# Routing map of a mixture of experts: fp32 one-hot pairs, owners on 12 partitions, and the shared expert split around the map

**Profiler page.** The page is one execution under the profiler, slowest core; times in us unless marked ns, Lnnn a source line. Parts: engine busy times, 40 slices in busy tenths (PEclk is TensorE's granted clock), DMA queues, the critical chain, the costliest instruction groups (busy, mean ns, idle before and its releaser), DMA issues.

```text
span 606.8 us, 10098 instructions
## 1 busy us (share of the span) xinstructions
PE 436.1 (72%) x2636; PEld 338.3 (56%) x2637; DVE 338.3 (56%) x970; ACT 276.6 (46%) x666; POOL 350.5 (58%) x420
## 2 busy tenths in 40 slices
PE   0667888988887766799635689787888888799200
PEld 0225555655665643465524578677677777699100
DVE  5487999899878425912981233333433433355273
ACT  1455786787775334245202233332333332345385
POOL 4436798798657332157507566566566566544294
PEclk9976999999997896799857588999998899999755
DMA  4492010010011015030002344444444454453572
GB/s 135 121 369 76 2 35 18 17 35 17 17 36 36 1 35 171 5 130 1 0 0 78 113 172 147 170 168 150 159 180 148 154 184 147 167 194 132 149 201 83
DMA packets 45021, 62.97 MB, mean 104 GB/s; under 512 B 5964, under 2 KB 27980, under 8 KB 44984
## 3 DMA queue, kind: packets, MB, share of 16 engines
q1 hardware_dynamic: 40184, 52.71, 25.2%
q0 software_dynamic: 4800, 9.84, 5.7%
HBM read 21.82 MB, written 9.11 MB: 51 GB/s over the span
## 4 chain that ended last, share of the span: by engine, by line
PE 33%; another core or an unknown queue 8%; DVE 5%; issue 5%; DMA 3%; SPq 3%; POOL 2%; ACT 2%; DVEq 0%; ACTq 0%; POOLq 0%
PE bank L1319 16%; PE bank L1337 8%; PE bank L1274 3%; PE bank L1282 3%; DMA bias_rows<-bpart 1%; DVE oh_lane L1090 1%; PE bank L1311 1%; DVE actT L1126 1%; SPq L890 1%; SPq L889 1%; PE bank L1266 1%; SPq L873 1%; ACT ash L1229 1%; DMA out<-ash 1%
## 5 line engine op out<-in xcount | busy, mean ns | idle before, releaser
L1319 PE MATMUL bank<-xT,w 128*128 128x128 f32 x900 | 134.8, 296 | 18.3 <-issue 10.4
L1319 PEld LDWEIGHTS bank<-xT,w 128*128 128x128 f32 x900 | 117.2, 203 | 27.7 <-issue 15.2
L1126 DVE SCALAR_TENSOR_TENSOR actT<-bank,tile_bias,gl 128x128 f32<-128x128 f32 x225 | 70.2, 347 | 101.9 <-PE bank L1319 67.9
L954 POOL DMA_INDIRECT routed_rows<-yo,row_out x75 | 74.0, 986 | 79.9 <-DVE yo L1132 71.0
L1210 ACT ACTIVATE gl<-bank,tile_bias 128x128 f32<-128x128 f32 x225 | 69.8, 367 | 69.1 <-PE bank L1319 49.5
L949 POOL DMA_INDIRECT xg<-token_table,row_in x75 | 72.7, 970 | 37.9 <-issue 22.6
L1337 PE MATMUL bank<-we_sb,actT 128*128 x450 | 68.7, 291 | 19.8 <-DVE yo L1132 15.9
L1337 PEld LDWEIGHTS bank<-we_sb,actT 128*128 128x128 f32 x450 | 59.1, 200 | 26.2 <-issue 26.1
L1204 ACT ACTIVATE xT<-bank 128x128 f32<-128x128 f32 x75 | 21.1, 282 | 106.2 <-remote 68.6
L1132 DVE COPY yo<-bank 128x128 f32<-128x128 f32 x75 | 21.8, 291 | 54.8 <-remote 23.4
L962 POOL TENSOR_TENSOR ash<-ash,gsh 128x512 f32<-128x512 f32 x16 | 22.0, 1395 | 29.7 <-ACT ash L1184 29.7
(11 more groups left out here) (190 smaller groups left out, 863.9 us busy)
## 6 DMA issues: line engine op xcount, KB each, us to landing
w<-we_sb SPq DMA_DIRECT2D x75, 384.0 KB
we_sb<-we SPq DMA_DIRECT2D x1, 4608.0 KB
x_all<-x SPq DMA_DIRECT2D x8, 256.0 KB, 2.8
token_table<-xnc SPq DMA_DIRECT2D x8, 256.0 KB, 2.3
xnT_all<-xnTc SPq DMA_DIRECT2D x8, 256.0 KB, 2.3
x_all<-routed_rows SPq DMA_DIRECT2D x8, 256.0 KB, 4.6
xnT_all<-routed_rows SPq DMA_DIRECT2D x8, 256.0 KB, 5.2
out<-ash SPq DMA_DIRECT2D x8, 256.0 KB, 2.3
```

What stands on the lines that cost most here:

```text
L954: ng.indirect_dma_start(routed, bass.IndirectOffsetOnAxis(ap=row_out[:, n:n + 1], axis=0), yo[n % U][:, :], None).then_inc(scattered[n % U ...
L1126: nv.scalar_tensor_tensor(actT[n % UA][:, at], ps_a[j][:, 0:P], tile_bias[:, j, n:n + 1], gl[n % 2][:, at], ALU.add, ALU.mult).then_inc(s2 ...
L1319: return nt.matmul(to[:, 0:P], w1[m][:, off:off + P], xT[m][:, :], start=True, stop=True)
```

**Old kernel.**

- time, median of 3 runs: 606.44 us (604.23 to 609.81)
- the profiled execution's own time: 608.48 us
- its span in the profile: 606.8 us
- TensorE busy (matmul / weight load): 436.1 us (72%) / 338.3 us (56%)
- VectorE busy: 338.3 us (56%)
- ScalarE busy: 276.6 us (46%)
- GpSimd busy: 350.5 us (58%)
- mean DMA rate: 104 GB/s

**Reference program.**

```python
x = _layernorm(x + attn(x))                 # layer norms, time mixing, WKV scan, channel mixing
ys = _geglu(xf @ Ws1 + bs1) @ Ws2 + bs2     # shared expert, hidden width 256
logits = (xf @ Wr + br) / TAU
top_val, top_idx = jax.lax.top_k(logits, 2)
top_w = jax.nn.softmax(top_val, axis=-1)
h = jnp.einsum('nd,edh->enh', xf, We1) + be1[:, None, :]      # 12 experts, hidden width 384
yE = jnp.einsum('enh,ehd->end', _geglu(h), We2) + be2[:, None, :]
yr = jnp.einsum('end,ne->nd', yE, w)        # w: the two weights per token, else 0
x = _layernorm(x + ys + yr)
```

**Change tried.** The map takes one fp32 pair per column: a one-hot lane (128 wide) and a one-hot tile scaled by the entry's number plus one (75 of 76 columns used), each made by one `tensor_scalar` with per-partition scalars, and one narrow fp32 matmul. Tile owners are found on 12 partitions, one per expert, and TensorE folds them to one row; the packed word has one part. Three shared chunks stay ahead of the map on TensorE; five stand behind it, and for these VectorE does bias and gating and adds the result into `x_all`. The normed rows are written in place into `x_all` and `xnT_all` and the relay tiles, the DMA of the transposed rows and the load of `xn_all` are gone. There are 25 gather buffers (in `x0_all`) instead of 15. The loops of the first block, of the shared expert, of the map and of TensorE's tiles are unrolled.

```diff
-    UX = 3 * U
+    UX = 5 * U
...
-            for i in range(DEPTH):
-                run(i)
-            with eng.Fori(DEPTH, CH) as i:
-                run(i)
-            for i in range(CH, CH + DEPTH):
+            for i in range(CH + DEPTH):
                 run(i)
...
-                sp.dma_start(table_v[:, ds(c * CT, CT), :], xnc[:, :, :]).then_inc(s["table_written"], 16)
-                sp.wait_ge(s["xnT_ready"], c + 1)
-                sp.dma_start(xnT_all[:, ds(c * W, W)], xnTc[:, :]).then_inc(s["xnT_kept"], 16)
+                sp.dma_start(table_v[:, ds(c * CT, CT), :], x_all[:, ds(c * CT, CT), :]).then_inc(s["table_written"], 16)
...
-                apply("3", xnc, x3c).then_inc(s["xn_ready"], 1)
+                apply("3", x_all[:, ds(c * CT, CT), :], x3c).then_inc(s["xn_ready"], 1)
...
-                na.activation(xnTc[:, :], pT[:, :], ACT.Copy).then_inc(s["xnT_ready"], 1)
+                na.activation(xnT_all[:, ds(c * W, W)], pT[:, :], ACT.Copy).then_inc(s["xnT_ready"], 1)
...
-            sp.dma_start(xn_all[:, :, :], table_v).then_inc(s2["xn_loaded"], 16)
...
             shared_act(0)
-            g.wait_ge(s2["xn_loaded"], 16)
-            with g.Fori(1, CH - 2) as c:
+            for c in range(1, EARLY):
                 shared_act(c)
                 shared_add(c - 1)
...
-            shared_add(CH - 1)
+            shared_add(EARLY - 1)
...
-            routed_by(nv.tensor_tensor(before[:, :, :], cumt[0:1, :].unsqueeze(1).to_broadcast([1, TILES, E]),
-                                       lane_f[0:1, 0:TILES].unsqueeze(2).to_broadcast([1, TILES, E]), ALU.is_le))
-            routed_by(nv.tensor_reduce(owner_f[:, :], before[:, :, :], AX.X, ALU.add))
...
+            def map_batch(q):
+                b = q % 2
+                after2(v, "map_used", q - 1)
+                for j in range(JB):
+                    at = q * JB + j
+                    nv.tensor_scalar(oh_lane[b][:, j, :], lane_f[:, :], lane_j[:, at:at + 1], None, ALU.is_equal)
+                    last = nv.tensor_scalar(tile_val[b][:, j, :], lane_f[:, 0:TILES + 1], tile_j[:, at:at + 1],
+                                            entry[:, at:at + 1], ALU.is_equal, ALU.mult)
+                last.then_inc(s2["tiles_ready"], 1)
+
+            map_batch(0)
+
+            nv.tensor_tensor(edge_on[:, :, :], edge_of[0:E, :, :], ident[0:E, 0:E].unsqueeze(1).to_broadcast([E, 2, E]), ALU.mult)
+            routed_by(nv.tensor_scalar(tile_no[:, :], lane_f[0:E, 0:TILES], 1.0, cumt[0:E, E - 1:E], ALU.add, ALU.min))
+            routed_by(nv.tensor_reduce(edge_at[:, :], edge_on[:, :, :], AX.X, ALU.add))
+            routed_by(nv.tensor_scalar(beyond[:, :], tile_no[:, :], edge_at[:, 0:1], None, ALU.is_gt))
+            nv.scalar_tensor_tensor(of_expert[:, :], tile_no[:, :], edge_at[:, 1:2], beyond[:, :], ALU.is_le,
+                                    ALU.mult).then_inc(s2["of_expert_ready"], 1)
+
+            map_batch(1)
...
+            routed_by(nv.tensor_reduce(packed_f[:, :], owner_at[:, :, :], AX.X, ALU.add))
+            nv.tensor_copy(packed[:, :], packed_f[:, :]).then_inc(s2["owner_ready"], 1)
+
+            nv.tensor_scalar(pad_f[:, :], lane_f[:, 0:TILES], float(P), pad_at[:, 0:1], ALU.mult, ALU.add)
+            for q in range(2, NQ):
+                map_batch(q)
...
+            def shared_late(c):
+                for j in range(HS):
+                    v.wait_ge(s2["sh_up"], c * HS + j + 1)
+                    v.wait_ge(s2["sh_gelu"], c * HS + j + 1)
+                    if j == 0:
+                        v.wait_ge(s2["sh_out"], c)
+                    nv.scalar_tensor_tensor(ash[:, j, :], sh_ps[j][:, :], col(BS1 + j), gsh[:, j, :], ALU.add,
+                                            ALU.mult).then_inc(s2["sh_late"], 1)
+
+            def shared_sum(c):
+                v.wait_ge(s2["sh_out"], c + 1)
+                v.wait_ge(s["table_written"], CH * 16)
+                at = slice(c * CT, (c + 1) * CT)
+                nv.tensor_tensor(x_all[:, at, :], x_all[:, at, :], sh_y[:, :].rearrange("p (n c) -> p n c", c=C),
+                                 ALU.add).then_inc(s2["sh_summed"], 1)
...
-                    last = nt.matmul(ps_map[:, 0:2 * TILES], oh_lane[b][:, j, :],
-                                     tile_val[b][:, j, :, :].rearrange("p a n -> p (a n)"),
...
+                    last = nt.matmul(ps_map[:, 0:TILES], oh_lane[b][:, j, :], tile_val[b][:, j, 0:TILES],
+                                     start=q == 0 and j == 0, stop=q == NQ - 1 and j == JB - 1)
...
-            for c in range(2, LEAD):
+            for c in range(2, EARLY):
                 shared_in(c)
                 shared_out(c - 1)
...
-            shared_in(LEAD)
-            shared_out(LEAD - 1)
+            shared_out(EARLY - 1)
+            map_batch(0)
             spread_owner()
-            shared_in(CH - 1)
-            shared_out(CH - 2)
+            map_batch(1)
             bias_of_tiles()
-            pair(0)
+            for q in range(2, NQ):
+                map_batch(q)
+            shared_in(EARLY)
+            for c in range(EARLY + 1, CH):
+                shared_in(c)
+                shared_out(c - 1)
             shared_out(CH - 1)
-            with t.Fori(1, NQ // 2 - 1) as h:
-                pair(h)
-            pair(NQ // 2 - 1)
...
-            group(0)
-            with t.Fori(1, LAST) as r:
-                group(r)
-            e_end = group(LAST)
-            second(UA - 1, TILES - 1, e_end)
+            for r in range(TILES // UX):
+                e_end = group(r)
+            second((TILES - 1) % UA, TILES - 1, e_end)
```

More of the change, by code:

```diff
@@ L178, in build @@
         ntl = sb("ntl", [P, E])
-        cumt = sb("cumt", [P, E])
+        edge_of = sb("edge_of", [P, 2, E])
+        first, cumt = edge_of[:, 0, :], edge_of[:, 1, :]
+        edge_on = sb("edge_on", [E, 2, E])
+        edge_at = sb("edge_at", [E, 2])
+        tile_no = sb("tile_no", [E, TILES])
+        beyond = sb("beyond", [E, TILES])
         start = sb("start", [P, E])
@@ L191, in build @@
         SPAN = U + 1
-        LOW = 4
-        assert LOW * BITS < 24 and (SPAN - LOW) * BITS < 24 and SPAN * BITS < 32
+        assert SPAN * BITS <= 24
         places = sb("places", [1, SPAN])
         owner_at = sb("owner_at", [1, GROUPS, SPAN])
-        part_of = [sb(f"part_of{n}", [1, GROUPS]) for n in range(2)]
-        part_int = [sb(f"part_int{n}", [1, GROUPS], I32) for n in range(2)]
+        packed_f = sb("packed_f", [1, GROUPS])
         packed = sb("packed", [1, GROUPS], I32)
[L199 to L203, removed]
+        oh_lane = [sb(f"oh_lane{b}", [P, JB, P]) for b in range(2)]
+        tile_val = [sb(f"tile_val{b}", [P, JB, TILES + 1]) for b in range(2)]
         row_pad = sb("row_pad", [P, TILES])
@@ L209, in build @@
         ash = sb("ash", [P, HS, W])
+        ysh = sb("ysh", [P, CT, C])
         routing_buffers = ExitStack()
@@ L223, in build @@
         more = scratch("more", [P, E, NT])
-        before = scratch("before", [1, TILES, E])
         routing_buffers.close()
-        xg = [sb(f"xg{m}", [P, C]) for m in range(UX)]
+        xg = [x0_all[:, m, :] for m in range(UX)]
         xT = [sb(f"xT{m}", [P, P]) for m in range(U)]
@@ L344, in prepare @@
                 v.wait_ge(s["iotas"], 1)
-                nv.tensor_copy(lane_bf[:, :], lane_i[:, :])
                 nv.tensor_copy(lane_f[:, :], lane_i[:, :])
                 nv.tensor_copy(part_f[:, :], part_i[:, :])
-                nv.tensor_copy(left_bf[:, :], left_i[:, :])
+                nv.tensor_scalar(pad_at[:, :], part_i[:, :], SLOTS + 1, None, ALU.add)
+                nv.tensor_copy(entry[:, :], left_i[:, :])
                 nv.tensor_copy(thr_f[:, :], thr_i[:, :])
@@ L756, in router @@
                 for n in range(CT):
-                    last = nt.matmul(pT[:, n * E:(n + 1) * E], xnTc[:, n * P:(n + 1) * P], wrt_sb[:, :],
+                    last = nt.matmul(pT[:, n * E:(n + 1) * E], xnT_all[:, c * W + n * P:c * W + (n + 1) * P], wrt_sb[:, :],
                                      start=True, stop=True)
@@ L837, in build @@
         s2 = {}
-        for n in ("route prefix_ready totals_ready fall_exp gap_ready rows_zero rows_moved shared_rows_moved xn_loaded "
+        for n in ("route prefix_ready totals_ready fall_exp gap_ready rows_zero rows_moved shared_rows_moved "
                   "tiles_step tiles_ready map_used rows_step owner_known owner_spread of_expert_ready bias_psum bias_ready owner_ready "
-                  "sh_gate sh_up sh_gelu sh_raw sh_act sh_out sh_taken sh_added "
+                  "sh_gate sh_up sh_gelu sh_raw sh_act sh_late sh_out sh_taken sh_added sh_summed "
                   "rows_ready xT_psum xT_ready gate_ready up_ready gelu_ready act_ready y_ready yo_ready "
@@ L905, in _ @@
                 sp.wait_ge(stored[b], CH // 2 * 16)
-        def tiles(eng, group):
-            group(0)
-            with eng.Fori(1, LAST) as r:
-                group(r)
```

(149 more changed lines are left out.)

52 lines of the change are left out of this document (14 added, 38 removed).

**Predicted.** It took VectorE's wait and map, then its four operations a tile, as the limits. Gains of 9 us (earlier tiles), 10 (first tiles), 5 (last tiles) and 6 (unrolled code) sum to 30 us: 576 us, range 556 to 595.

**After the run.** The edit cost 0.68% of the run time.

The changed kernel took 612.30 us (median; 608.68 to 615.32) against 608.37 us for the kernel before in the same comparison: a ratio of 1.0068, 95% interval 1.0049 to 1.0087. It is slower by 0.7%, where 30 us of gain were forecast. The profiled execution took 610.32 us, with a span of 608.6 us.

What follows compares the result with a forecast made beforehand.

Steps and rivals of the forecast that it cites:

- about 10 us back at the start: First stretch of the tile stage: with 25 gathers issued under the shared chunks, about 10 us is won.
- Row numbers at 281 us: Map on VectorE: started at about 252 us, 23.5 us for 64 columns plus 5 us owner steps; rows 36 us earlier.
- The five shared chunks: Shared-expert chunks behind the map on TensorE: 6 to 7 us each, 30 to 35 us for five, before the tiles.
- the 313 us forecast: Start of the tile stage, after the late shared chunks: about 313 us instead of 322, 9 us won.
- Fewer gathers among the tiles: End of the tile stage: the last 25 tiles are free of gathers instead of 15, 5 us more won.
- Straight code: Unrolled code in place of loops: may give some 6 us.
- The prediction's way to end slower: Unrolled code starves TensorE half a microsecond per tile, narrow operations do not overlap, start gains lost: 618 us; slower 0.05.

**Why the prediction was wrong.**

**The main cause.** The change is slower because its 25 gathers, issued back to back, lie over the five shared-expert chunks behind the map, and TensorE's semaphore increments are held (they arrive late) while the gathers run. VectorE stood 21.27 us before the gating of one chunk, for an increment whose matmul had started at 307.58 us and which was recorded at 325.995 us. With 5 gathers ahead instead of 25 the first tile was turned (transposed on TensorE, the start of the tiles) at 325.7 us instead of 345.1 us, and the kernel took 605.1 us instead of 612.3 us. With all 25 but a 0.65 us fill between them it was turned at 323.3 us, and the kernel took 595.3 us: 2.4% under the kernel before (ratio 0.976, interval 0.9729 to 0.979), where the change as given is 0.7% over it.

**The step that failed.** The prediction said that "with 25 gathers issued under the shared chunks I expect about 10 us back at the start", and took the five shared chunks at their own price of 30 to 35 us. So it let gathers and chunks overlap at no cost. The overlap cost 22 us: from the row numbers (the end of the map, when the gathers can start) to the first turn 54.7 us passed with 25 gathers ahead, 32.6 us with 5. The 10 us did come back: from the first turn to the first result copy 7.0 us passed instead of 19.6 us. But they were not won, they were moved. What the first tiles had paid for was not GpSimd's being late with its scatters, as I read it (GpSimd itself waited 3.04 us for the first result), but the burst: in the kernel before with only 5 of its gathers issued ahead the first result was copied 8.0 us after the first turn. The cost went where the burst went, and the burst of 25 cost more than one of 15 (with 15 ahead in the changed kernel, row numbers to first turn took 40.7 us). Held back until the shared chunks were done, the same 25 gathers put 31.6 us between the first turn and the first copy. The sign could have been seen in the trace of the kernel before: VectorE's 5.96 us wait before the first result copy ended "remote" (no instruction that could have ended it ended near) at 340.19 us, and the matmul that it waited for had started at 328.14 us.

**Row numbers at 281 us: mis-sized by 9 us.** The forecast had the map done and the row numbers ready at 281 us. They came at 290.4 us, though routing began 3.7 us earlier than before. A pair of VectorE's narrow fp32 operations, one pair for each of the map's columns, took 0.425 us (eight pairs in 3.41 us), not 0.37: 27.2 us for 64 instead of 23.5 us. Four of the first ones took 1.3 to 1.4 us each while GpSimd multiplied and added for the early shared chunks. And VectorE waited for TensorE, 2.4 us between its batches and 3.8 us at the end: TensorE's map matmuls took 0.444 us a column (7.11 us for 16 columns) at the lower clock level (granted clock 0.50 from 262 to 289 us). I had priced TensorE's part of the map at nothing.

**The five shared chunks: right in size.** With a fill between the gathers, the first tile is turned 33 us after the map's last matmul (323.3 us after 290.2 us); forecast were 30 to 35 us for five chunks. Even then the tiles start 10 us after the 313 us forecast, 9 us of it by the map, and 2.7 us later than in the kernel before, so on the start of the tiles this change had nothing to win. What the kernel with the fills gains lies behind it: 14.0 us from the first turn to the first copy (5.6 us instead of 19.6 us) and 8.4 us in the last 24 copies. It loses 4.0 us in the tiles between (167.9 us instead of 163.9 us), where scatters and gathers issued in turn, one each 1.29 us, hold increments again: two tiles took 15.8 us there.

**Fewer gathers among the tiles: right, and under-sized.** 5 us were forecast, for 25 tiles without a gather at the end instead of 15; the last 24 result copies took 52.4 us instead of 61.3 us, 8.8 us less. A tile with a gather beside it took 3.22 us, one without took 2.18 us. The forecast had read the kernel before as free of gathers from 500 to 560 us; its last gather starts at 531.9 us and ten lie in that window, so the 2.7 us a tile read there is a mixture of both kinds.

**Straight code: no harm seen.** The prediction's way to end slower, that unrolled code would leave TensorE short of instructions, did not happen. Idle time put down to issue before the weight loads of the tile projections was 15.2 + 26.1 us before and 5.1 + 31.8 us after. The Trainium skill says, on the page "Runtime: NRT & Kernel Launch" (Instruction fetch mechanics), that a long kernel doesn't need to "fit in IRAM" and that its instructions are streamed. These rows agree. The forecast's 6 us for straight code stood on no row, and no run tells them apart: how much of the 3.7 us earlier routing is due to the unrolled loops and how much to the relay copies that went away was not tried.

**What stays open.** The runs show that gathers issued back to back hold TensorE's increments, and that with a fill between them, at a pitch of 1.75 us, they did not. They do not show where on the chip the increments wait, nor whether the increments alone wait or the end of the matmuls too, since the profile's ends of matmuls are modelled. Nor do they tell the slower pitch from GpSimd's other work between two gathers as the cure.

**What to carry to other kernels.**

A prefetch that is only "issued earlier" is not free: look at which engine's hand-overs lie under it, and give a burst of gathers some room between them, or let it run where few waits hang on TensorE. A wait that ends "remote", with the engine that should have released it long done, can be a delayed increment, and is a cost to be named before anything is moved beside it. And when two stages are made to overlap, price the one that had been idle as well: TensorE's narrow fp32 matmuls at its lower clock set the end of the map.

**What the runs showed of the hardware that was not expected.**

- Under 25 gathers at 1.25 us each, TensorE's semaphore increments came 3 us late (matmul at 299.50 us, increment at 302.72 us) after the burst had lasted 9 us, and 18 us late (307.58 to 325.995 us) in its second half; the pile came off at 42 ns an increment some 3 us after the last gather had landed (323.2 us, then 325.995 us). VectorE's and ScalarE's came on time.
- At a pitch of 1.75 us, with GpSimd busy 26.16 of the 30 us from 290 us on, the fills included, no such delay was seen in the shared chunks: there the increment of an output's last matmul at 305.67 us was recorded at 305.90 us.
- In the same execution, with scatters and gathers in turn, one each 1.29 us from 336.6 to 348.3 us, the increment of a matmul at 341.28 us was recorded at 351.267 us, so the delay is not tied to gathers alone.
- From 262 to 289 us TensorE was busy 26.67 of 27 us, with fp32 matmuls of 75 columns (the map's, and 2.8 us of others), and its granted clock there was 0.50, the lower of its two levels.
